# Local attention with each head's dimensions split into two halves in separate tiles, four row groups for the scores, the query norm applied in the exponential and the sums applied at the end

**Profiler page.** One profiled execution on the slowest core, in us unless ns is written; L12 is line 12 of the kernel. 1 busy time (PEld: TensorE's weight loads), 2 busy tenths in 40 slices (PEclk: granted clock), 3 DMA queues, 4 the chain that ended last, 5 costly groups with the idle time before them and its releaser, 6 DMA issues. The chain is left out here.

```text
span 1036.8 us, 12377 instructions; the slowest of 8 cores (1022.9 to 1036.8 us)
## 1 busy us (share of the span) xinstructions
PE 846.2 (82%) x4440; PEld 533.1 (51%) x4440; DVE 458.8 (44%) x1019; ACT 402.9 (39%) x844; POOL 94.1 (9%) x113
## 2 busy tenths in 40 slices
PE   4796289999966899968989948388997796999597
PEld 2372134444423787856545513155765564766465
DVE  0538256774233444462315543425664222655322
ACT  1320055555543323322132234355663334675331
POOL 0005000000000000000000000033221003232000
PEclk9975589999997889886898988789999898999889
DMA  7249910000030000000100005040000000000000
GB/s 214 102 147 153 213 26 3 1 3 2 1 122 1 2 1 1 1 0 2 41 1 0 1 23 221 27 147 1 1 2 1 0 1 1 1 1 2 1 0 26
DMA packets 29660, 38.63 MB, mean 37 GB/s; under 512 B 5096, under 2 KB 20200, under 8 KB 29472
## 3 DMA queue, kind: packets, MB, share of 16 engines
q1 hardware_dynamic: 29600, 37.84, 13.4%
HBM read 31.81 MB, written 5.92 MB: 36 GB/s over the span
## 5 line engine op out<-in xcount | busy, mean ns | idle before, releaser
L770 ACT ACTIVATE ca_pt<-ca_p_s 128x512 f32<-128x512 f32 (+3 forms) x192 | 84.5, 494 | 115.5 <-PE ca_p_s L687 95.8
L786 DVE TENSOR_REDUCE ca_mp<-ca_p 128x1 f32<-128x512 f32 (+3 forms) x152 | 77.7, 556 | 37.9 <-PE ca_p L664 29.4
L684 PE MATMUL ca_p_s<-ca_qs,ca_ks 99*128 99x512 bf16 (+3 forms) x192 | 59.9, 340 | 24.7 <-DMA ca_qs<-ca_mt 24.5
L664 PE MATMUL ca_p<-ca_ks,ca_qs 96*128 96x512 bf16 (+3 forms) x152 | 54.2, 364 | 9.1 <-DVE ca_mp L786 5.9
L1447 PE MATMUL lo_p_o<-lo_pt,lo_v 128*64 128x128 f32 x320 | 43.5, 279 | 7.1 <-DVE lo_pt L1622 4.3
L1538 ACT ACTIVATE lo_pr<-lo_p_s,lo_nm 128x256 f32<-128x256 f32 x80 | 36.8, 472 | 31.2 <-DVE lo_nm L1606 31.2
L1447 PEld LDWEIGHTS lo_p_o<-lo_pt,lo_v 128*64 128x64 f32 x320 | 33.8, 136 | 28.1 <-issue 12.1
L684 PEld LDWEIGHTS ca_p_s<-ca_qs,ca_ks 99*128 99x128 bf16 x192 | 19.7, 104 | 49.6 <-issue 26.5
L699 PE MATMUL ca_p_o<-ca_pt,ca_vg 128*32 128x512 f32 (+3 forms) x384 | 41.6, 506 | 0.1
L1606 DVE TENSOR_REDUCE lo_nm<-lo_p_s 128x2 f32<-128x512 f32 x40 | 25.8, 685 | 32.7 <-PE lo_p_s L1422 32.7
L1378 PE MATMUL lo_p_q<-lo_gx,g_lo_wq 128*128 128x128 f32 x176 | 25.6, 307 | 15.2 <-POOL lo_gx L1354 15.2
(11 more groups left out here) (329 smaller groups left out, 1802.4 us busy)
## 6 DMA issues: line engine op xcount, KB each, us to landing
part_dram<-sp_part SPq DMA_DIRECT2D x12, 256.0 KB, 2.5
g_ml_w<-in_mlp_w_dram SPq DMA_DIRECT2D x2, 1536.0 KB, 11.2
ca_qs<-part_dram SPq DMA_DIRECT2D x18, 128.0 KB, 12.9
ca_ks<-part_dram SPq DMA_DIRECT2D x18, 128.0 KB, 13.8
v_dram<-sp_v SPq DMA_DIRECT2D x2, 1024.0 KB, 4.8
g_wmod<-in_wmod_dram SPq DMA_DIRECT2D x1, 1536.0 KB, 11.3
ca_vg<-v_dram SPq DMA_DIRECT2D x3, 512.0 KB, 15.0
g_tab<-in_tab_dram SPq DMA_DIRECT2D x1, 1536.0 KB, 9.3
```

Of the source, the lines that this page charges most:

```text
L664: ins = pe.matmul(bank[:, 0:c1 - c0], qs[r][0:R0, j, t * P:(t + 1) * P], ks[r][0:R0, j, c0:c1], start=True, stop=not diag)
L684: ins = pe.matmul(p_s[j][:, c0:512], ks[u][0:R0 + 3, j, kt * P:(kt + 1) * P], qs[u][0:R0 + 3, j, n * 512 + c0:(n + 1) * 512], start=True, ...
L770: act.activation(pt[:, x % 2, j, c0:512], p_s[j][:, c0:512], ACT.Exp).then_inc(s_ex, 1)
L786: dve.tensor_reduce(mp[:, t, c, j:j + 1], bank[:, 0:c1 - c0], AX_X, ALU.max).then_inc(s_mx[n % 2], 1)
```

**Old kernel.**

| what | value |
|---|---|
| time, median of 3 runs | 1085.62 us (1045.13 to 1090.78) |
| profiled execution | 1038.82 us; span of its slowest core (core 1) 1036.8 us |
| spans of the 8 cores | 1022.9 to 1036.8 us; granted TensorE clock 0.872 to 0.898 |
| busy over the span | TensorE 82%, VectorE 44%, ScalarE 39%, GpSimd 9% |
| first local stage | first work 670.6 us, first score product at 703.9 us, last write of its result `g_Z` at 802.1 us |
| second local stage | last window's `g_Z` written soon after its last score product (961.9 us) |
| steady distance between two windows | 20.23 us |
| table loads of ScalarE in these stages | 22, 1283 ns each |
| GpSimd product of 128x512 f32 | 1267 ns |
| mixing stage | transfers end near 635 us, VectorE's last work ends at 653.8 us |

**Computes.**

```python
DIM, HEADS, DIM_HEAD, WINDOW, QK_SCALE = 256, 8, 64, 128, 8.0
def _layer(x, wqkv, qs, ksc, wo, ...):
    h = shift_token(x)                       # second half of the channels from one token earlier
    q, k, v = split(h @ wqkv)                # 8 heads of 64
    q = l2norm(q) * qs
    k = l2norm(k) * ksc
    q, k = rotary_xpos(q, k)                 # q*cos*s + rotate_half(q)*sin*s ; k with 1/s
    # windows of 128 queries, each against its own and the previous 128 keys
    sim = einsum(q * QK_SCALE, k);  sim = where(mask, -max, sim)
    o = softmax(sim) @ v
    x = x + o @ wo
    ...                                      # then the MLP
def rotate_half(x):  x1, x2 = split(x, 2);  return concatenate([-x2, x1])
```

**Modification.** The weights' columns are reordered on the host, so that for each group of four heads one tile holds the first 32 dimensions of every head and a second tile the last 32; four heads then lie in four groups of 32 rows. The rotation becomes products with two tables (already multiplied by the learned scale and by 8 for queries), and sums of crossed halves on GpSimd. The tables are built by GpSimd, 8 operations of 128x768 each, in the mixing stage and in the first MLP stage. Key norms are taken over the sum of both halves' squares (256 columns); query norms come out with tokens on partitions (four products with a moving side of 4 columns) and go into the scale of the exponential. The scores of all 8 heads are one block of products in four banks. The sums' reciprocals are expanded, transposed (4 more transposes) and multiplied into the values' result. Token slices are read in place instead of from a copy, and the skipped window projects no queries.

```diff
+def rotary_tables(pool, sem, src, dst, gam):
+    for x in range(2):
+        up = 1.0 if x else 8.0
+        for h in range(2):
+            pool.tensor_scalar(dst[:, x, 0, h, :], src[:, 2 * x, :], gam[:, x, h:h + 1], up, ALU.mult, ALU.mult).then_inc(sem, 1)
+            pool.tensor_scalar(dst[:, x, 1, h, :], src[:, 2 * x + 1, :], gam[:, x, h:h + 1], -up if h else up, ...)
 def window_stage(...):
...
             def _(pool):
-                pool.memset(kt[:, :, :, :], 0.0)
-                pool.memset(v[:, :, :], 0.0)
-                def prepare(i):
-                        ins = pool.tensor_copy(gx[:, k, :], YL[:, k, BACK + off(i) - k:...])
-                        pool.tensor_tensor(halves(ta[:, x]), halves(xe[:, x]), t_, ALU.mult)
-                        pool.tensor_tensor(tb[:, x, :], tb[:, x, :], ta[:, x, :], ALU.add)
+                def key_sums(i):
+                    pool.tensor_tensor(s2[:, :, :], sqk[:, :, 0, :], sqk[:, :, 1, :], ALU.add)
+                    for h in range(2):
+                        ins = pool.tensor_tensor(kr[:, :, h, :], kc[:, :, h, :], ks[:, :, 1 - h, :], ALU.add)
+                def query_sums(i):
+                    for h in range(2):
+                        ins = pool.tensor_tensor(qt[:, :, h, :], qc[:, :, h, :], qs[:, :, 1 - h, :], ALU.add)
+                def expand(i):
+                    pool.tensor_copy(rse[:, :, :], rs[:, :]...to_broadcast([P, 4, 2, DH]))
...
             def _(pe):
-                def squares(i, x):
-                    pe.matmul(p_ss[:, :], g["blk64"][:, :], sq[:, x, :], start=True, stop=True)
-                def turn(i, x):
-                    pe.matmul(p_ro[:, :], g["rot64"][:, :], xe[:, x, :], start=True, stop=True)
+                def key_norms(i):
+                    pe.matmul(p_x[:, 0:KW], g["blk32"][:, :], s2[:, :, :]..., start=True, stop=True)
+                def query_norms(i):
+                    for r in range(2):
+                        for h in range(2):
+                            ins = pe.matmul(p_x[:, KW + r:KW + HEADS:2], sqq[:, r, h, :], g["blk32"][:, 0:P:32], start=(h == 0), stop=(h == 1))
-                def scores(i, r):
-                    for e in range(2):
-                        pe.matmul(p_s[e][:, :], idb[:, :], mk..., start=True, stop=False)
-                    for mi in range(MH):
-                        for e in range(2):
-                            own = slice(64 * e, 64 * e + 64)
-                            ins = pe.matmul(p_s[e][:, mi * KW:(mi + 1) * KW], qt[own, m, :], kt[own, m, :, :], ..., tile_position=(64 * e, 0))
+                def scores(i):
+                    for b in range(4):
+                        pe.matmul(p_s[:, b, :], idb[:, :], mk, start=True, stop=False)
+                    for r in range(2):
+                        for h in range(2):
+                            for b in range(4):
+                                rows_ = slice(32 * b, 32 * b + 32)
+                                ins = pe.matmul(p_s[:, b, r * KW:(r + 1) * KW], qt[rows_, r, h, :], kt[rows_, r, h, :, :], ..., tile_position=(32 * b, 0))
+                    ins.then_inc(s_sc, 1)
-                def values(i, j):
-                    for mi in range(MH):
-                        for x in range(KW // P):
-                            ins = pe.matmul(p_o[64 * e:64 * e + 64, m * WIN:(m + 1) * WIN], ..., tile_position=(0, 64 * e))
+                def values(i, b):
+                    for x in range(2):
+                        for r in range(2):
+                            ins = pe.matmul(p_o[64 * r:64 * r + 64, b * WIN:(b + 1) * WIN], ..., tile_position=(0, 64 * r))
+                def spread(i):
+                    for m in range(HM):
+                        ins = pe.transpose(p_x[:, m * WIN:(m + 1) * WIN], rse[:, m, :, :]..., g["ident"][:, :])
+                for i in own:
+                    n, more = i + 1, i + 1 < n_win
+                    if more: project_k(n)
+                    if i > skip: output(i - 1)
+                    transposes(i, 0)
+                    if more: project_q(n)
+                    transposes(i, 1); values(i, 0)
+                    if more: key_norms(n)
+                    transposes(i, 2); values(i, 1)
+                    if more: query_norms(n); project_v(n)
+                    transposes(i, 3); values(i, 2)
+                    spread(i)
+                    values(i, 3)
+                    if more: scores(n)
+                output(n_win - 1)
...
             def _(act):
+                own order: exps(i, 0), square_k(n), exps(i, 1..3), square_q(n), turned(i, 1), roots(n), value_copy(n), turned(i, 3), spread(i)
-                    act.activation(xe[:, x, :], (p_q, p_k)[x][:, :], ACT.Copy, scale=gam[:, x:x + 1])
+                        act.activation(pr[:, b, r, :], p_s[:, b, r * KW:(r + 1) * KW], ACT.Exp, bias=nm[:, h:h + 1], scale=rq[:, h:h + 1],
+                                       accum_out=sm[:, h:h + 1])
...
             def _(dve):
-                        dve.tensor_tensor(pr[:, r, e, :, :], pr[:, r, e, :, :], sm..., ALU.mult)          # divided before the transposes
+                    dve.tensor_tensor(kc, grouped(k_bank(i)), turned_table(1, 0, i), ALU.mult)            # and ks, qc, qs
+                    dve.tensor_tensor(os_[:, :, :], p_o[:, :]..., rb[:, :, :], ALU.mult)                  # the sums, at the end
+                own order: maxima 0, 1, turn_k(n), maxima 2, 3, add(i - 1), turned 0, reciprocals, turn_q(n), turned 2, floors(n), finish_k(n), normalise(i)
```

More of the change, by code:

```diff
@@ L1304, in window_stage @@
[L1304 to L1315, removed]
+        wq, wk, wv, wo = (g[f"{tag}_{n}"] for n in "wq wk wv wo".split())
@@ L1316, in window_stage, with kslot, vslot @@
         s_te = (s_tea, s_teb)
         YL, Z = g["YL"], g["Z"]
[L1318 to L1324, removed]
+        own = range(skip, n_win)
         def off(i):
             return (i - skip) * WIN
-        def slot(i):
+        def kslot(i):
             return (i - skip) % 2
+        def vslot(i):
+            return (i - skip) % 3
@@ L1366, in _ @@
-                for i in range(n_win):
-                    prepare(i)
+                if not skip:
+                    pool.memset(kt[:, :, :, 1, :], 0.0).then_inc(s_ini, 1)
+                    pool.memset(v[:, 2, :], 0.0).then_inc(s_ini, 1)
+                    pool.wait_ge(s_ini, 2)
+                def key_sums(i):
+                    pool.wait_ge(s_sqk, i + 1)
+                    pool.wait_ge(s_ss, i)
+                    pool.tensor_tensor(s2[:, :, :], sqk[:, :, 0, :], sqk[:, :, 1, :], ALU.add).then_inc(s_s2, 1)
+                    pool.wait_ge(s_k2, 2 * i + 2)
+                    pool.wait_ge(s_ke, i)
+                    for h in range(2):
+                        ins = pool.tensor_tensor(kr[:, :, h, :], kc[:, :, h, :], ks[:, :, 1 - h, :], ALU.add)
+                    ins.then_inc(s_kr, 1)
@@ L1369, in _, with project_k @@
+                for i in range(skip + 1):
+                    key_sums(i)
+                query_sums(skip)
+                for i in own:
+                    if i + 1 < n_win:
+                        key_sums(i + 1)
+                        query_sums(i + 1)
+                    expand(i)
             @block.tensor
             def _(pe):
[L1371 to L1375, removed]
+                def project_k(i):
+                    if i > skip:
+                        pe.wait_ge(s_ve, i)
@@ L1427, in transposes @@
[L1427 to L1434, removed]
+                def key_norms(i):
+                    pe.wait_ge(s_s2, i + 1)
+                    pe.wait_ge(s_n2, i)
+                    pe.wait_ge(s_out, max(0, att(i) - 1))
+                    pe.matmul(p_x[:, 0:KW], g["blk32"][:, :], s2[:, :, :].rearrange("p r n -> p (r n)"), start=True, stop=True).then_inc(s_ss, 1)
@@ L1451, in values @@
-                    ins.then_inc(s_o, 1)
-                def output(i, more):
+                    for x in range(2):
+                        vs = vslot(i if kslot(i) == x else i - 1)
+                        for r in range(2):
+                            h = 4 * r + b
+                            ins = pe.matmul(p_o[64 * r:64 * r + 64, b * WIN:(b + 1) * WIN], v[:, vs, h * DH:(h + 1) * DH],
+                                            pt[:, b % 2, r, x, :], start=(x == 0), stop=(x == 1), tile_position=(0, 64 * r))
@@ new lines, in values, with output @@
+                    ins.then_inc(s_o, 1)
+                def spread(i):
+                    a = att(i)
+                    pe.wait_ge(s_rse, a + 1)
+                    if i + 1 < n_win:
+                        pe.wait_ge(s_n2, i + 2)
+                    for m in range(HM):
+                        ins = pe.transpose(p_x[:, m * WIN:(m + 1) * WIN], rse[:, m, :, :].rearrange("p r e -> p (r e)"), g["ident"][:, :])
+                    ins.then_inc(s_sp, 1)
+                def output(i):
+                    pe.wait_ge(s_rb, att(i) + 1)
@@ L1461, in output @@
```

(153 more changed lines are left out.)

406 lines of the change are left out of this document (198 added, 208 removed).

**Forecast.** TensorE's work per window was taken to bound the local stages. Steady windows -8 us, prologues -7 and -3.5, last windows -1.5 each: sum -21 us, 2%, with 1045 us the lowest time before; predicted 1024 us, range 1000 to 1068.

**After the run.** Run time went down by 4.3%.

| what | before | changed |
|---|---|---|
| time, median | 1065.38 us (4 runs, 1040.42 to 1090.78) | 997.97 us (4 runs, 991.72 to 1002.63) |
| profiled execution, span of its slowest core | 1038.82 us, 1036.8 us | 996.46 us, 994.4 us |
| spans of the 8 cores | 1022.9 to 1036.8 us | 980.7 to 994.4 us |
| first local stage: start to first scores | 32.8 us | 20.1 us |
| second local stage: start to first scores | 19.5 us | 9.7 us |

The ratio of the comparable runs is 0.957, 95% interval 0.947 to 0.967: faster by 4.3%. (The medians of the kernel before hold runs in which one half of the chip ran at a lower clock; the ratio leaves those out, so 1065 and 998 should not be divided.)

A forecast was written before the change was run, and what follows sets the result against it.

The forecast's parts named there:

- What bounds the windows: Local stages' steady windows: TensorE sets the pace, busy 25.00 of 25 us; VectorE's and ScalarE's shorter work is off the path.
- Rotation and square sums: Per local window: dropping them saves 1.9 and 1.7 us; new norms give back about 1.1 us, four transposes 0.5 us.
- The values in two column groups: Local windows: values alternate between two column groups and should overlap, 4.1 to about 2.3 us.
- The scores: Local windows: 32 passes in place of 16, still 132 ns each if weight loads cost the same; block grows 1.9 us.
- The window's sum: Steady local window: TensorE's work about 18.3 us, with about 1 us of waits 19.2 us; eight distances give -8 us.
- The starts: Local stages' prologues: no memsets or copies ahead, one query projection and two rotations fewer; about 7 us and 3.5 us saved.
- The last windows: Last window of each local stage: loses its division on the path, -1.5 us each.
- The tables: Rotation tables: expected to fit under the mixing and MLP stages.
- The rival: Serial score loads, no value overlap, longer root wait: window 21.5 us, kernel 1050 us; chance of slower by over 2% 0.12.

**Why the prediction was right in direction and half of the size.**

The main cause of the measured 4.3% is the local stages' TensorE path: 22.5 of the 42.4 us between the traces lie between the start of the two stages and their first scores, 13.1 us in the steady windows, 5.0 us in the last windows. The forecast had 21 us in all, with 10.5 for the starts, 8 for the steady windows and 3 for the last ones, so more than half of what it missed lies in the starts. There a run each shows two parts of the gain, and about 7 us up to the first scores are known as a difference only.

- **What bounds the windows.** The prediction had TensorE's work as the pace, with about 1 us of waits in the changed kernel. TensorE is busy for 16.96 of 18.26 us, with waits of 1.3 us. With four products of 512 columns a window put back, it was busy for all of 20.06 us and windows took 20.06 us. The kernel before took 20.23 us a window. So the step holds, with the limit that the window grew by only 1.8 of the 3.4 us added.
- **Rotation and square sums.** Forecast as 3.6 us a window, against about 1.6 us for new norms and transposes. The rotation's 24.3 us are gone and the square sums' 25.0 us became 19.2 us in all, as key sums of 8.0 us and query sums of 11.2 us; the added transposes took 6.6 us. From start to start in one window the new products take 0.54, 0.92 and 0.65 us, 2.1 us together and not 1.6. The step holds, with its price 0.5 us short. The eight passes with 4 moving columns took 0.92 us a window, 115 ns each though next to nothing moves through them.
- **The values in two column groups.** Forecast 4.1 to 2.3 us a window; measured 4 x 0.59 = 2.4 us. With each block's heads in one column group again the block took 1.02 us and the window 19.54 us; with the alternation inside the block undone, nothing changed (0.59 us, ratio 0.960). So the gain was right and the given reason, alternation, was not needed: it is enough that the block spans both groups. In both orders the passes start in pairs 6 to 14 ns apart, a pair about every 110 ns, so TensorE began passes of the second head ahead of passes of the first that were issued before them. The Trainium skill's "TensorE: Matmul & The Clock Gate", Part 3, describes small products on different tiles of the array as running at the same time; the trace agrees (74 against 128 ns a pass).
- **The scores: the step that failed.** The prediction kept 132 ns a pass, taking serial weight loads as the limit "whatever the row groups overlap", and so added 1.9 us a window. Measured: 61 ns a pass, 32 passes in 1.94 us, less than the 2.12 us of the 16 passes before. With only two row groups alternating, the same 32 passes took 2.91 us and windows 19.20 us (ratio 0.973 against 0.957). The mistake was to read 132 ns as the price of a load. It was the mean over a block in which two passes start together every 215 ns; in the changed kernel four start together every 215 ns, with a load for each. Part 3 of "TensorE: Matmul & The Clock Gate" in the Trainium skill says that a weight load overlaps products under way where the row group differs; the 61 ns agree with it, as one load is recorded with 185 ns.
- **The window's sum.** 19.2 us forecast, 18.26 measured: the scores about 2.1 us too much (1.94 us in place of 2.12 and 1.9 more), the new products 0.5 and the waits 0.3 us too little, the rest small errors. Over eight distances the gain was 13.1 us in place of 8.
- **The starts: mis-sized.** Forecast -7 and -3.5 us, measured -12.6 and -9.9 us. The forecast named memsets, copies, one query projection and two rotations, gave no price for any of them, and left out the clock and the separate banks. Reading tokens in place and not waiting for the memsets, done alone in the kernel before, took 2.5 us of waiting away in each stage. In the first stage that gave 2.5 us on four cores, and 4.8 us on the four where the full clock came back earlier. In the second it gave 5.2 us on the median core, as TensorE kept its full clock up to the first scores without the 3.87 us pause. In the changed kernel, sending the first windows' projections through one bank instead of several cost 4.6 and 2.3 us up to the first scores, and 3.1 and 0.7 us up to the second window's. About 7 us up to the first scores were not taken apart.
- **The last windows.** Forecast -1.5 us each, for the division that leaves the path; measured -2.1 and -2.9 us. No run tests the reason.
- **The tables.** They were expected to hide, and did: in the mixing stage GpSimd builds them from 636.7 to 644.5 us, ahead of the end of VectorE's last work at 652.1 us, and in the first MLP stage from 781.2 to 788.7 us, where the second local stage starts at 835.3 us; one operation takes about 0.9 us.
- **The rival.** A window of 21.5 us by serial loads, no overlap and a longer wait for the roots; none of the three came about. Its 1050 us do not follow from its window either: 1.3 us more in eight distances add 10 us to 1045, and the 13.5 us forecast for the starts and last windows would bring that to about 1042. The point of 1024 us was 2% below the lowest time before, the measured change is 4.3%; the median of 998 us lies 2 us below the lower end of the range, which was wide because of times up to 1090.78 us before.

**What to carry to other kernels.**

The mean distance between passes on two tile groups says little about four: look at the starts of the single passes to see how many begin together and how long one group is taken (here 215 ns), and put the serial case in as the rival. When a stage begins behind a barrier, price a wait of TensorE by what follows it as well: here 2.5 us of memset and copy cost 5.2 us in the second stage, so let the first product depend on nothing that another engine must still prepare. Once TensorE has waits of its own (here 1.3 us a window for ScalarE), the next saving on it may pay only in part; that is inferred from work added, where 1.6 of 3.4 us did not show.

**What the runs showed of the hardware.**

- fp32 score passes of 256 columns at full clock, as the mean of a block: 132 ns on two groups of 64 rows, 91 ns on two and then two more groups of 32 rows, 61 ns on four groups of 32 rows. Behind all three stands one distance of 215 ns between passes of one row group. The 91 ns are under 215 / 2 because the second two groups began while the first two still had three pairs to start.
- Four value products (64 columns of weights, 128 moving columns) take 1.02 us in one column group and 0.59 us spread over two, in either order of the program. The records do not name the head of a pass; that later passes start ahead of earlier ones is read from the pairs.
- After 3.87 us without products at a stage's start the granted clock was 0.79 and then 0.64 in the next two stretches of 6 us, a mix of full and half clock; after 1.39 us it stayed at 1.00 up to the first scores. The length of one pause does not settle it. Ahead of the second stage's first scores the changed kernel waits 2.27 us, and the 32 passes behind it then took 3.47 us, with a granted clock of 0.67 over the 5.1 us from 844.9 us; with the four products a window added, the wait was 2.26 us and the passes took 2.01 us, on all eight cores. So the changed kernel still loses time to the clock at its starts: in its first stage a wait of 2.84 us for GpSimd's sums of squares was followed by a clock of 0.55 and a value projection of 3.68 us in place of 1.96. "TensorE: Matmul & The Clock Gate" of the Trainium skill, Part 1, describes such a gate with two levels, half and full, released by activity; the trace agrees with full and half (the 16 passes of 128 columns in 3.01 us against 2.02).
- A GpSimd product of a table with a scalar for each partition took 904 ns for 128x768, a sum of two tensors 727 ns for 128x256: per element the one with two tensors takes 2.4 times as long.
